# Stores of the slot tiles' results issued by SyncE, and ScalarE's high parts of expert weights directly behind silu, in a mixture-of-experts stage

**Profiler page.** How to read it: one execution, slowest core, us unless ns; L and a number is a source line. 1 busy time by engine, 2 the same in 40 slices (tenths; PEclk the granted TensorE clock), 3 DMA queues, 4 the chain that set the end, 5 groups by cost and what they waited for, 6 DMA issues and landing times.

```text
span 842.4 us, 14366 instructions
## 1 busy us (share of the span) xinstructions
PE 781.1 (93%) x5344; PEld 609.7 (72%) x5345; DVE 529.3 (63%) x974; ACT 410.4 (49%) x552; POOL 116.3 (14%) x140
## 2 busy tenths in 40 slices
PE   3998999999998799979999998899999999998998
PEld 3998999899998366657766755666676666765666
DVE  6699999999998599784297546633333333323343
ACT  4889897888887645413423335422222222221111
POOL 0000000000000011113301110135211111027500
PEclk9999999999999899969999999999999999999999
DMA  9650212021111300506990001411111111113200
GB/s 361 205 170 31 62 31 64 32 65 32 62 36 31 100 1 3 223 1 184 290 217 15 14 24 33 134 35 38 39 33 44 33 39 37 26 32 84 83 23 20
DMA packets 25752, 62.86 MB, mean 75 GB/s; under 512 B 4556, under 2 KB 13024, under 8 KB 25584
## 3 DMA queue, kind: packets, MB, share of 16 engines
q1 hardware_dynamic: 15296, 42.50, 16.9%
q0 software_dynamic: 4224, 10.58, 4.5%
q10 hardware_dynamic: 6192, 9.24, 3.0%
HBM read 54.69 MB, written 7.61 MB: 74 GB/s over the span
## 4 chain that ended last, share of the span: by engine, by line
PE 51%; DVE 27%; ACT 13%; issue 7%; DMA 1%; POOL 1%; ACTq 0%; SPq 0%; DVEq 0%; POOLq 0%
PE ps L1698 14%; PE ps L1586 9%; PE ps L1711 8%; PE ps L1601 6%; DVE split L921 5%; ACT split L642 4%; PE ps L1417 4%; ACT feat L633 4%; DVE feat L914 3%; PE ps L1705 3%; PE ps L1533 3%; DVE ex L1257 3%; ACT feat L632 2%; DVE scratch L1101 2%; DVE wp L1100 2%
## 5 line engine op out<-in xcount | busy, mean ns | idle before, releaser
L1698 PE MATMUL ps<-ex,sx_t 128*128 x600 | 142.6, 379 | 6.0 <-DVE sx_t L1333 3.8
L1434 PE MATMUL ps<-w,split 128*128 (+1 forms) x1536 | 130.3, 246 | 9.6 <-DVE split L921 9.5
L1434 PEld LDWEIGHTS ps<-w,split 128*128 128x128 f16 x1536 | 126.1, 98 | 14.4 <-issue 11.0
L1417 PE MATMUL ps<-w_tok_sb,feat 128*128 (+1 forms) x704 | 119.0, 330 | 13.1 <-ACT feat L633 12.8
L1417 PEld LDWEIGHTS ps<-w_tok_sb,feat 128*128 128x128 f32 x704 | 115.5, 192 | 13.0 <-issue 13.0
L1586 PE MATMUL ps<-x,sh 128*128 128x512 f16 (+2 forms) x600 | 116.4, 337 | 0.0
L1698 PEld LDWEIGHTS ps<-ex,sx_t 128*128 128x128 f16 x600 | 58.3, 98 | 64.8 <-issue 12.4
L1331 DVE TENSOR_SCALAR sx_t<-ps 128x256 f16<-128x256 f32 x40 | 17.0, 425 | 132.3 <-PE ps L1691 132.2
L805 ACT ACTIVATE sh_h<-ps,gu_down 128x512 f32<-128x512 f32 x48 | 33.0, 687 | 119.6 <-PE ps L1586 116.1
L1711 PE MATMUL ps<-ex_dn_sb,hid_t 128*128 x480 | 85.2, 328 | 4.8 <-ACT hid_t L849 4.8
L1264 DVE SCALAR_TENSOR_TENSOR sh_h<-ps,gu_down,sh_h 128x512 f32<-128x512 f32 x48 | 35.8, 749 | 82.5 <-ACT sh_h L805 82.2
(11 more groups left out here) (213 smaller groups left out, 957.4 us busy)
## 6 DMA issues: line engine op xcount, KB each, us to landing
stage<-gu SPq DMA_DIRECT2D x36, 320.0 KB, 3.0
ex_raw<-gu SPq DMA_DIRECT2D x8, 768.0 KB, 21.2
ex_raw<-gu SPq DMA_DIRECT2D x16, 384.0 KB, 23.6
ex_dn_sb<-ex_dn SPq DMA_DIRECT2D x8, 576.0 KB, 8.2
x_sb<-x_t SPq DMA_DIRECT2D x8, 512.0 KB, 7.4
w_tok_sb<-w_tok ACTq DMA_DIRECT2D x1, 4032.0 KB, 17.5
slots_y<-sy ACTq DMA_DIRECT2D x40, 96.0 KB, 1.6
rows_x<-xn POOLq DMA_DIRECT2D x4, 512.0 KB, 6.9
```

Of the source, the lines that this page charges most:

```text
L1417: ins = mm(ps[:, j, 0:D], feat[slot_][:, which, j * P:(j + 1) * P], flat[:, bass.ds((3 * t + i) * 2 * D + which * D, D)], start=first and ...
L1434: ins = mm(ps[:, j, D:2 * D], split[i - 1][:, low, which, j * P:(j + 1) * P], weights(w_low, which), start=False, stop=last and which == 1 ...
L1698: ins = mm(ps[:, 3 * n + q, :], sx_t[n][:, x, k], ex16[:, bass.ds(e * SPLIT + at_, PIECE)], start=m == 0, stop=m == 4)
```

**Starting point.**

- median of 3 runs: 844.98 us (844.61 to 845.17)
- the profiled execution: 844.27 us, span 842.4 us
- TensorE matmuls (PE): 781.1 us busy, 93%
- VectorE (DVE): 529.3 us, 63%
- ScalarE (ACT): 410.4 us, 49%
- GpSimd (POOL): 116.3 us, 14%
- high parts, L821, 16: 24.6 us busy; idle before them 15.3 us, ended by DVE sy L1344
- hidden columns, L849, 40: 31.8 us busy
- stores of `sy`, L853, 40 of 96 KB: 1.6 us from issue to landing

**Reference program.**

```python
def _swiglu_all(x, gw, uw, dw):
    """x: [T,H]; gw,uw: [E,I,H]; dw: [E,H,I] -> [T,E,H]"""
    g = jnp.einsum('th,eih->tei', x, gw)
    u = jnp.einsum('th,eih->tei', x, uw)
    h = jax.nn.silu(g) * u
    return jnp.einsum('tei,ehi->teh', h, dw)
scores = softmax(x @ gate_w.T)
topk_w, topk_idx = top_k(scores, 2)         # weights then normalised to sum 1
routed_all = _swiglu_all(x, routed_gate, routed_up, routed_down)   # E = 8, I = 768, H = 192
routed_out = jnp.einsum('teh,te->th', routed_all, combine)
shared_out = _swiglu_all(x, shared_gate, shared_up, shared_down).sum(axis=1) / 2
out = shared_out + routed_out
```

**Patch.** The stores of the 40 results are issued by SyncE's program, eight peeled and the rest in a loop, with the load of the second shared expert's weights between them. ScalarE's program has no stores left: its high parts stand directly behind silu, and its silu and hidden columns follow one another without a wait for the result's copy. The wait of each store (`s_rye`), the semaphores that it raises (`s_rst`) and VectorE's waits on them are as before.

```diff
--- before.py
+++ after.py
@@ -518,10 +518,20 @@
             for e in range(NE):
                 load_gate_up(ex_raw[:, e], NS + e, s_exw[2 * e // NE])
 
+            def store(j, n):
+                sp.wait_ge(s_rye, j + 2)
+                sp.dma_start(slots_y[bass.ds(j * P, P), :], sy[:, n]).then_inc(s_rst[n], 16)
+
+            for i in range(PEEL + 1):
+                for n in range(2):
+                    store(2 * i + n, n)
             sp.wait_ge(s_ya, B + 2)
             sp.wait_ge(s_exlow, 2 * NE)
             load_gate_up(sh_raw[1], 1, s_shw[1])
             sp.dma_start(sh_dn_sb[1][:], sh_dn[1]).then_inc(s_shw[1], 16)
+            with sp.Fori(PEEL + 1, SLOT_TILES // 2) as i:
+                for n in range(2):
+                    store(2 * i + n, n)
 
             for b in range(B):
                 sp.wait_ge(s_ya, (B + 2) + b + 1)
@@ -848,30 +858,22 @@
                 act.wait_ge(s_ht, j + 1)
                 nc.scalar.copy(hid_t[n][:], ps[:, 6:8, :].rearrange("p a n -> p (a n)")[:, 0:FF].rearrange("p (c n) -> p c n", c=FC)).then_inc(s_hte, 1)
 
-            def store(j, n):
-                act.wait_ge(s_rye, j + 2)
-                act.dma_start(slots_y[bass.ds(j * P, P), :], sy[:, n]).then_inc(s_rst[n], 16)
-
             silu(0, 0)
             hidden_columns(0, 0)
             silu(1, 1)
-            store(0, 0)
             for p in split_beside(1):
                 high_part(p)
             for i in range(1, PEEL):
                 for n in range(2):
                     hidden_columns(2 * i + n - 1, 1 - n)
                     silu(2 * i + n, n)
-                    store(2 * i + n - 1, 1 - n)
                     for p in split_beside(2 * i + n):
                         high_part(p)
             with act.Fori(PEEL, SLOT_TILES // 2) as i:
                 for n in range(2):
                     hidden_columns(2 * i + n - 1, 1 - n)
                     silu(2 * i + n, n)
-                    store(2 * i + n - 1, 1 - n)
             hidden_columns(SLOT_TILES - 1, 1)
-            store(SLOT_TILES - 1, 1)
             act.wait_ge(s_rg, SLOT_TILES)
             with act.Fori(0, B) as b:
                 for c in range(FC):
```

**Estimate beforehand.** TensorE was to set the pace in the split stage: 8.4 us there plus 0.5 behind the last tile made 8.9, less 0.3 given back, for a forecast of 836.4 us, range 835.2 to 838.6.

**Outcome.** Faster: a run takes 0.71% less time than it did.

| | before | after |
|---|---|---|
| median, 6 runs each | 845.52 us | 839.66 us (839.02 to 840.60) |
| ratio | | 0.9929, 95% interval 0.9917 to 0.9942 |
| span of the profiled execution | 842.4 us | 838.0 us |
| TensorE matmuls busy | 781.1 us | 780.2 us |

The kernel became 5.9 us faster, 0.7%. It was compared twice more beside the kernel before: 843.7 us against 845.99 us (4 and 7 runs, ratio 0.997, 0.9943 to 0.9997) and 840.51 us against 845.8 us (6 and 17 runs, ratio 0.9948, 0.9929 to 0.9967).

What follows compares the result with a forecast made beforehand.

Steps and rivals of the forecast that it cites:

- the ring: Split stage, one tile's period before: result copy, store issue, high part, two low parts, slot columns, hidden product, next copy; 7.81 us.
- The stage: Routed stage, about 500 to 540 us: five tiles go from 7.81 us to TensorE's 6.13, 8.4 us gained.
- 0.3 given back: Taken off the summed gain of 8.9 us because VectorE has only 0.4 us of slack per tile.
- The period of 6.13: TensorE's time for a tile without splitting, (557.38 - 545.12) / 2 us, taken as the pace after the change.
- VectorE's slack: Split stage: VectorE needs 5.74 us per tile, just under TensorE's 6.13, leaving only 0.4 us.
- The 0.5 us behind the last tile: Shared expert's first silu no longer waits for the last store; TensorE's 0.55 us wait there should go, 0.5 gained.
- The 32 tiles behind the stage: Remaining tiles: TensorE is busy 59.53 of 60 us, so freeing ScalarE of the store issue brings nothing.
- The rival: Remaining 32 tiles: late SyncE stores make VectorE wait for result buffers, 0.3 us or more each, 846.5 us; slower 0.02.

**Why the prediction was right on the main mechanism and wrong on the time.**

The prediction was 836.4 us, in a range of 835.2 to 838.6; measured were 839.66 us, against 845.52 us before.

**The main cause.** ScalarE's high parts stood behind a store that waited for VectorE's copy of the previous result, and VectorE's low parts waited for the high parts. With the high parts ahead of that wait the ring is open. Moving the high parts alone, with all stores left where they were, took the kernel from 845.99 to 837.71 us; moving the stores alone took it to 847.83. The 5.9 us of the change are that gain less what follows.

**The stage, forecast at 8.4 us less 0.3 given back: right, and a little small.** The prediction said that five tiles go from 7.81 us to TensorE's own 6.13. They went to 6.06, and six tiles from 45.12 us to 36.38 us in each of the three traces of the changed kernel, 8.74 us less. The period of 6.13 was the mean of two tiles, 6.07 and 6.19 us, read where TensorE's loop begins; every second tile of that loop takes longer, 6.4 us further on. In the peeled part none does. VectorE's slack, forecast at 0.4 us for each tile, was enough: 0.17 us was seen idle, and nothing had to be given back.

**The 0.5 us behind the last tile: this step failed, in size and in sign.** The prediction took TensorE's wait of 0.55 us at the first down product of the second shared expert for time on the path. It did vanish, and nothing came of it, since 14 us later TensorE waits for rows gathered from the stored results, and the way to those rows begins with the last result's store, not with TensorE. With SyncE issuing, just this store came later: from the copy of the last result to TensorE's return it took 17.2 us in place of 16.4. With the last store given back to ScalarE it took 16.4 again, with the 0.55 us back as well. The term was -0.5 and should have been +0.8. That alone takes the forecast from 836.4 to 837.7 us, still within its range; the rest of the miss lies in the clock behind this wait and in parts of the kernel that the prediction put at nothing.

**The clock behind this wait.** TensorE's granted clock falls from 2.4 to 1.2 GHz around its return from this wait: at 759.0 us with the change, 2.4 us ahead of the return, and at 766.7 us in the kernel before, 0.5 us behind it. Busy time of each engine by stretch (PE, PEld, DVE, ACT, POOL, then the granted clock as a share of 2.4 GHz), first with the change, then of the kernel before:

```profile
755.00:760.00 5.00, 1.65 (x8) 0.56 (x6) 0.81 (x3) 0.69 (x1) 3.78 (x4) 0.90 0.30 78
760.00:765.00 5.00, 3.56 (x10) 2.86 (x11) 3.32 (x8) 0.00 (x0) 3.83 (x4) 0.50 0.29 77
```

```profile
760.00:765.00 5.00, 3.01 (x16) 1.50 (x14) 1.05 (x4) 0.97 (x2) 3.79 (x4) 1.00 0.30 79
765.00:770.00 5.00, 3.81 (x12) 2.74 (x13) 3.08 (x8) 0.00 (x0) 3.91 (x4) 0.67 0.30 79
```

The 16 matmuls behind the wait took 5.28, 5.12 and 5.66 us in the three traces with the change, 4.81 and 4.71 in the two before: 0.3 to 0.9 us more. The slower stretch lasted 6.8 us after waits of 4.79, 4.93 and 4.78 us, and 3.4 us after waits of 3.18 and 3.21. That the wait's length decides it isn't shown: with a wait of 3.18 us and the high parts moved alone it lasted 6.8 us (6.03 us for the 16 matmuls), and with the last store by ScalarE and 3.17 us of waiting there was none, and 3.13 us for the 16. The kernel with the last store by ScalarE took 835.97 us beside 843.7 us for the whole change. Between the profiled executions of the two, 833.7 and 839.1 us, the clock at this place makes 2.0 us, the way from the last copy to TensorE's return 0.94, and the start of the kernel 2.45.

**What wasn't forecast at all: the kernel's own spread.** The range was built from one trace of before, and that trace had the earliest start of the stage of all eight: tile 2 at 499.83 us. The same kernel, traced again, had it at 501.92; the changed one at 502.21, 503.34 and 502.89. One reason can be read in the start of TensorE's work. The rows are of 15 to 20 us, first of the two traces of the unaltered kernel before, then of one with the change:

```profile
15.00:20.00 5.00, 5.00 (x30) 5.00 (x29) 4.35 (x6) 3.77 (x5) 0.00 (x0) 1.00 0.92 387
```

```profile
15.00:20.00 5.00, 5.00 (x23) 5.00 (x22) 4.30 (x6) 3.77 (x5) 0.00 (x0) 1.00 0.91 382
```

```profile
15.00:20.00 5.00, 5.00 (x22) 5.00 (x22) 4.14 (x6) 3.77 (x5) 0.00 (x0) 1.00 0.90 379
```

TensorE is busy for all 5 us and gets through 30, 23 and 22 of the same matmuls. Its first matmuls start about 0.32 us apart, 9 of them in the first trace, 16 in the second and 17 in the third, and all behind them 0.16 us apart; the trace's record of the granted clock begins, at 2.4 GHz, where the steps change, at 15.7, 18.0 and 18.3 us. The Trainium skill, page "TensorE: Matmul & The Clock Gate", section "What's actually happening", says that the number of matmuls run at the slower clock at the start differs between runs of one kernel; by that rule, the traces of the unaltered kernel agree (9 against 16). This makes half of the late start: the trace with the change is 1.2 us behind the first trace of before at 17 us, and 2.2 us at 298 us. Between the two lies a stretch of 3.4 us at 1.2 GHz, which began at 294.8 us with the change and at 288.8 us in that trace of before. The unaltered kernel's second trace goes the same way: 1.1 us behind, then 1.9, with the stretch at 294.5 us. That the stretch's place makes this second step fits both traces and wasn't tested. A second reason is the first load of `x_sb`, which let VectorE begin at 7.6 to 7.8 us in five traces and at 9.2 to 11.3 us in three.

**The sum.** By the first trace with the change: stage -8.74 and last store +0.79, shown by experiments, and clock behind it +0.47, whose tie to the change isn't shown; together -7.5 us. The 32 tiles behind the stage (+0.81) and the start (+2.38) were forecast at nothing, and differences of this size are seen between two traces of the unaltered kernel as well (+0.84 and +2.09). The three comparisons gave 5.9, 2.3 and 5.3 us. Whether part of the later start belongs to the change stays open: late `x_sb` loads were seen in three of five traces in which SyncE issues stores and in none of the three in which it doesn't. Too few traces to tell.

**The rival.** The slower way, SyncE's stores queued behind the shared expert's loads and VectorE short of result buffers, didn't come: from 500 to 540 us VectorE waited only for TensorE, and tiles 8 to 39 took 198.56 us in one trace with the change, 198.55 in one before. The Trainium skill, page "DMA: Bandwidth & Descriptors", section "Issuing engines are not separate DMA queues", says that transfers from any issuing engine run on the same 16 DMA engines, and that issuing from several engines at once saves only the time that a sequencer takes to issue. The traces agree on the whole: 1.6 us from issue to landing in the median with either issuer, and 0.42 us per tile saved with the stores moved and the high parts left behind the copy. The last store, 2.2 us against 1.66, is the exception.

**What to carry to other kernels.**

A store issued by a compute engine brings its wait into that engine's program: move the work that doesn't need the wait ahead of it, before thinking of another issuer. When a wait of the bottleneck engine is to be credited as gain, follow the chain past it to the next join, the place where the engine waits for another chain of work. Here that chain started at the last store and ran through its gathers: the engine's own wait ahead of the join was worth nothing, and what delayed the store counted in full. And take the range from more than one trace of the kernel before: here two traces of it put the same matmul 2.1 us apart.

**What was not expected of the hardware.**

The last store of 96 KB landed 2.18 to 2.42 us after its issue by SyncE and 1.65 to 1.66 us after issue by ScalarE, four traces each, while the median of all 40 was alike; with the steps of SyncE's loop ahead of the issue the first gather came 0.7 us later. In the four late cases an 8 KB packet on an instruction queue ran beside the store, in the other four none did, and a store that SyncE issued behind its loop landed in 1.63 us. So a loop's last transfer can land late; the packet as its cause is likely and not tested. And ScalarE issued a store (0.35 us) while its own activation still ran: with the high parts ahead, the issue at 507.85 us lay inside 3.03 us of high parts that began at 506.09, and cost its compute nothing.
